# Per-node scalars of a gated graph layer: as extra moving columns of a matrix product instead of a product and transposes of their own

**Trace summary.** How to read it: one execution, slowest core, us unless ns; L and a number is a source line. 1 busy time by engine, 2 the same in 40 slices (tenths; PEclk the granted TensorE clock), 3 DMA queues, 4 the chain that set the end, 5 groups by cost and what they waited for, 6 DMA issues and landing times.

```text
span 2620.5 us, 63291 instructions
## 1 busy us (share of the span) xinstructions
PE 2558.4 (98%) x22097; PEld 2291.7 (87%) x22097; DVE 2007.6 (77%) x6629; ACT 1409.9 (54%) x3925; POOL 918.1 (35%) x988
## 2 busy tenths in 40 slices
PE   7999999999999999999999999999999999999996
PEld 7888888898888898888898888898888898888884
DVE  4477878877878877878877877877877777877875
ACT  2355555655555655555655555655655655654653
POOL 3233333343333343333343333343333343333331
PEclk8999999999999999999999999999999999999998
DMA  4000000000000000000000000000000000000000
GB/s 136 7 1 12 11 11 1 10 10 10 10 10 0 10 10 10 10 10 0 10 10 10 10 10 0 10 10 10 10 10 0 10 10 10 10 10 1 11 7 9
DMA packets 44490, 29.90 MB, mean 11 GB/s; under 512 B 21264, under 2 KB 44048, under 8 KB 44432
## 3 DMA queue, kind: packets, MB, share of 16 engines
q1 hardware_dynamic: 44432, 29.13, 3.8%
HBM read 20.73 MB, written 8.39 MB: 11 GB/s over the span
## 4 chain that ended last, share of the span: by engine, by line
PE 84%; ACT 4%; DVE 3%; issue 1%; POOL 0%; ACTq 0%; DVEq 0%; POOLq 0%
PE bank L474 21%; PE bank L476 19%; PE bank L475 19%; ACT arena L606 4%; PE bank L1451 4%; PE bank L531 3%; PE bank L540 3%; PE bank L463 3%; PE bank L1441 3%; PE bank L551 3%; PE bank L1431 2%; PE bank L1462 2%; DVE arena L690 1%; PE bank L1261 1%; DVE arena L647 0%
## 5 line engine op out<-in xcount | busy, mean ns | idle before, releaser
L405 POOL TENSOR_SCALAR l_ve<-l_mv 128x2 f32<-128x2 f32 x128 | 29.0, 226 | 1031.2 <-DVE l_mv L390 1030.9
L474 PE MATMUL bank<-arena_r 128*128 128x256 f32 x1024 | 303.3, 296 | 0.2
L1605 ACT ACTIVATE b<-b,s_sh 128x256 f32<-128x256 f32 x496 | 246.7, 502 | 88.4 <-DVE s_sh L647 88.3
L476 PE MATMUL bank<-arena_r 128*128 128x256 f32 x1024 | 289.0, 282 | 0.0
L475 PE MATMUL bank<-arena_r 128*128 128x256 f32 x1024 | 289.0, 282 | 0.0
L1885 POOL TENSOR_TENSOR arena_r<-a,arena_r 128x512 fp32r<-128x512 f32 x128 | 166.2, 1299 | 329.6 <-ACT arena_r L1541 329.5
L1880 POOL TENSOR_TENSOR arena_r<-a,arena_r 128x512 fp32r<-128x512 f32 x128 | 166.2, 1299 | 171.6 <-ACT arena_r L1547 171.5
L474 PEld LDWEIGHTS bank<-arena_r 128*128 128x128 f32 x1024 | 194.6, 190 | 22.8 <-issue 22.2
L1775 DVE SCALAR_TENSOR_TENSOR b<-bank,b 128x256 f32<-128x256 f32 x496 | 184.8, 421 | 30.9 <-ACT b L1605 25.7
L475 PEld LDWEIGHTS bank<-arena_r 128*128 128x128 f32 x1024 | 195.2, 191 | 0.0
L476 PEld LDWEIGHTS bank<-arena_r 128*128 128x128 f32 x1024 | 194.8, 190 | 0.0
(11 more groups left out here) (304 smaller groups left out, 9060.5 us busy)
## 6 DMA issues: line engine op xcount, KB each, us to landing
x_in<-in_x SPq DMA_DIRECT2D x32, 256.0 KB, 2.8
out<-x SPq DMA_DIRECT2D x32, 256.0 KB, 2.1
adj_a<-in_adj SPq DMA_DIRECT2D x32, 64.0 KB, 2.5
adj_b<-in_adj SPq DMA_DIRECT2D x32, 64.0 KB, 1.9
a<-in_L_gnn_W SPq DMA_DIRECT2D x4, 256.0 KB, 3.4
b<-in_L_gnn_A_w SPq DMA_DIRECT2D x1, 1024.0 KB, 7.8
arena<-in_L_gnn_attn SPq DMA_DIRECT2D x4, 256.0 KB, 7.1
g_b_wh<-in_L_gnn_bW SPq DMA_DIRECT2D x1, 512.0 KB, 8.4
```

Of the source, the lines that this page charges most:

```text
L474: pe.matmul(out, w[0], x[0], start=first, stop=False)
L476: return pe.matmul(out, w[1], x[0], start=False, stop=last)
L1605: last = act.activation(R.e[h // QUAD][:, n, it, :], R.e[h // QUAD][:, n, it, :], ACT.Exp, bias=S.sh[:, it, h:h + 1], scale=-1.0, accum_ou ...
```

**Timings so far.**

- time, median of 3: 2617.25 us
- profiled execution, its own time: 2622.45 us
- span of the profiled execution: 2620.5 us
- granted TensorE clock, mean: 0.991
- PE busy: 2558.4 us (98%), 22097 matmuls
- VectorE busy: 2007.6 us (77%)
- ScalarE busy: 1409.9 us (54%)
- GpSimd busy: 918.1 us (35%)
- chain that ended last: PE 84%, ScalarE 4%, VectorE 3%

**Computes.**

```python
Wh = jnp.einsum('bni,hoi->bhno', h, W) + bW[None, :, None, :]     # 4 heads
e = jnp.einsum('bhno,hop->bhnp', Wh, attn)
scores = jnp.einsum('bhnp,bhmp->bhnm', e, Wh)
A_mat = jnp.tanh(jnp.where(adj[:, None, :, :], scores, 0.0))
hp = jax.nn.relu(jnp.einsum('bhnm,bhmo->bhno', A_mat, Wh))
...
return hf * coeff + ha * (1.0 - coeff)
```

**Patch.** The prepared columns for c stand behind the 256 columns of the first head's weights, in one tile of 260 columns, high and low. Stage g_wh_0 moves 260 columns instead of 256 in each of its twelve matmuls; as two outputs of 260 columns exceed a bank of 512, the two halves of the nodes go to BA[1] and BA[2]. VectorE adds the biases out of both banks, and writes c with two small additions. The stages g_c and g_c_t are gone from PE, the copy of the rows from ScalarE and the reduction from VectorE; the stages that are left keep their order. g_wh_1 now waits for c as well. Beside it, some waits are added on loads of the masks and on the high half of the tanh values.

```diff
-        G.w_t = [split_sb(f"g_w_t{h}", [P, T, DIM]) for h in range(HG)]
+        G.w_tc = split_sb("g_w_tc", [P, T, DIM + HG])
+        G.w_t = [part(G.w_tc, slice(None), slice(None), slice(0, DIM))]
+        G.w_t += [split_sb(f"g_w_t{h}", [P, T, DIM]) for h in range(1, HG)]
+        G.w_c = part(G.w_tc, slice(None), slice(None), slice(DIM, DIM + HG))
...
+                    sp.wait_ge(A.mask.sem, A.mask.all(g - 1))
...
+                    sp.wait_ge(S.mask.sem, S.mask.all(g - 1))
...
             # PE, g_wh(g, h)
                 if h:
                     pe.wait_ge(G.wh_f.sem, G.wh_f.at(g, h))
-                pe_node_major(pe, BA[1], G.xt, G.w_t[h]).then_inc(G.wh_psum.sem, 1)
-
-            def g_c(g):
-                pe.wait_ge(G.x_t_sb.sem, G.x_t_sb.at(g))
-                for kc in range(T):
-                    for half in range(2):
-                        last = pe.matmul(BA[2][0:2 * HG, 0:NODES], G.w_c_rows[:, kc, :], G.xt[half][:, kc, :],
-                                         start=(kc == 0 and half == 0), stop=(kc == T - 1 and half == 1))
-                last.then_inc(G.c_psum.sem, 1)
-
-            def g_c_t(g):
-                pe.wait_ge(G.c_sb.sem, G.c_sb.at(g, 1))
-                for it in range(T):
-                    last = pe.transpose(BA[2][:, NODES + it * P:NODES + (it + 1) * P],
-                                        G.c_all[:, it * P:(it + 1) * P], C.ident[:, :])
-                last.then_inc(G.c_psum.sem, 1)
+                    pe.wait_ge(G.c_sb.sem, G.c_sb.at(g))
+                if h == 0:
+                    for it in range(T):
+                        for kc in range(T):
+                            last = pe_product(pe, BA[1 + it][:, 0:DIM + HG],
+                                              part(G.xt, slice(None), kc, slice(it * P, (it + 1) * P)),
+                                              part(G.w_tc, slice(None), kc), kc == 0, kc == T - 1)
+                    last.then_inc(G.wh_psum.sem, 1)
+                else:
+                    pe_node_major(pe, BA[1], G.xt, G.w_t[h]).then_inc(G.wh_psum.sem, 1)
...
             # ScalarE, g_a(g, h)
+                if h >= 2:
+                    act.wait_ge(G.p_psum.sem, G.p_psum.at(g, h - 1))
...
-                elif stage == "g_c":
-                    act.wait_ge(G.c_psum.sem, G.c_psum.at(g, 1))
-                    if later(g):
-                        act.wait_ge(G.ha_psum.sem, G.ha_psum.all(g - 1))
-                    act.activation(G.c_rows, BA[2][0:2 * HG, 0:NODES], ACT.Identity, bias=G.b_c[:, :]).then_inc(G.c_sb.sem, 1)
...
             # VectorE, g_wh(g, h)
+                elif h == 0 and later(g):
+                    dve.wait_ge(G.tanh.sem, G.tanh.all(g - 1))
                 for it in range(T):
-                    last = dve.tensor_tensor(G.whf[:, h % 2, it, :], BA[1][:, it * DIM:(it + 1) * DIM],
-                                             G.b_wh[:, h * DIM:(h + 1) * DIM], ALU.add)
+                    src = BA[1 + it][:, 0:DIM] if h == 0 else BA[1][:, it * DIM:(it + 1) * DIM]
+                    last = dve.tensor_tensor(G.whf[:, h % 2, it, :], src, G.b_wh[:, h * DIM:(h + 1) * DIM], ALU.add)
                 last.then_inc(G.wh_f.sem, 1)
+                if h == 0:
+                    for it in range(T):
+                        last = dve.tensor_tensor(G.c[:, it, :], BA[1 + it][:, DIM:DIM + HG], G.b_c[:, :], ALU.add)
+                    last.then_inc(G.c_sb.sem, 1)
...
-                elif stage == "g_c_t":
-                    dve.wait_ge(G.c_psum.sem, G.c_psum.all(g))
-                    if later(g):
-                        dve.wait_ge(G.tanh.sem, G.tanh.all(g - 1))
-                    halves = BA[2][:, NODES:].rearrange("p (t c) -> p t c", t=T)[:, :, 0:2 * HG].rearrange("p t (a h) -> p t h a", a=2)
-                    last = dve.reduce_sum(G.c[:, :, :], halves, AX_X)
-                    last.then_inc(G.c_sb.sem, 1)
```

More of the change, by code:

```diff
@@ L58 @@
         ("a_probs_3", 0), ("a_values_0", 0), ("a_values_1", 0), ("d_out", 2), ("a_out", 0), ("b_m", 1), ("b_k", 1),
-        ("b_q", 1), ("g_x_t", 0), ("g_adj_t", 0), ("b_sem", 1), ("g_wh_0", 0), ("g_c", 0), ("g_z_0", 0),
[6 rows of a table removed]
+        ("b_q", 1), ("g_x_t", 0), ("g_adj_t", 0), ("b_sem", 1), ("g_wh_0", 0), ("g_z_0", 0), ("g_wh_1", 0),
[5 rows of a table added]
     ],
@@ L75 @@
         ("a_exps_3", 1), ("d_o_copy", 3), ("a_probs_0", 1), ("a_probs_2", 1), ("b_x_t", 2), ("a_o_copy", 1),
-        ("g_x_t", 1), ("g_c", 1), ("b_q", 2), ("g_z_0", 1), ("b_k", 2), ("b_unit_t", 2), ("g_z_1", 1), ("g_wh_0", 1),
+        ("g_x_t", 1), ("b_q", 2), ("g_z_0", 1), ("b_k", 2), ("b_unit_t", 2), ("g_z_1", 1), ("g_wh_0", 1),
     ],
@@ L89 @@
         ("b_sem", 2), ("d_stats", 3), ("g_wh_0", 1), ("b_unit", 2), ("g_z_0", 1), ("d_norm_out", 3), ("g_adj_t", 1),
-        ("g_c_t", 1), ("g_wh_1", 1), ("g_z_1", 1), ("b_mask_0", 2), ("b_mask_1", 2), ("b_mask_2", 2), ("b_mask_3", 2),
-        ("g_a_0", 1), ("g_z_2", 1), ("b_cut_0", 2), ("b_cut_1", 2),
+        ("g_wh_1", 1), ("g_z_1", 1), ("b_mask_0", 2), ("b_mask_1", 2), ("b_mask_2", 2), ("b_mask_3", 2), ("g_a_0", 1),
+        ("g_z_2", 1), ("b_cut_0", 2), ("b_cut_1", 2),
     ],
@@ L104 @@
         ("a_values_0", 0), ("a_values_1", 0), ("w_col_qk", 0), ("a_out", 0), ("g_adj_t", 0), ("w_sem", 0),
-        ("w_col_w", 0), ("g_x_t", 0), ("g_z_0", 0), ("g_c", 0), ("g_wh_0", 0), ("g_c_t", 0), ("g_z_1", 0),
[3 rows of a table removed]
-        ("g_ha_3_1", 0), ("g_ha_3_0", 0), ("g_ha_t", 0), ("g_gate_x", 0), ("a_x_t", 1), ("g_gate", 0), ("a_k", 1),
-        ("a_q", 1), ("a_v", 1), ("a_scores_0", 1), ("b_x_t", 0), ("a_scores_1", 1), ("b_m", 0), ("b_k", 0),
-        ("a_probs_0", 1), ("a_probs_1", 1), ("a_probs_2", 1), ("a_probs_3", 1), ("a_values_0", 1), ("a_values_1", 1),
@@ L112 @@
-        ("b_q", 0), ("a_out", 1), ("b_sem", 0), ("g_adj_t", 1), ("b_unit_t", 0), ("b_scores_0", 0), ("g_x_t", 1),
[7 rows of a table removed]
-        ("g_ha_t", 1), ("a_x_t", 2), ("d_q", 0), ("g_gate_x", 1), ("d_scores_0", 0), ("g_gate", 1), ("d_v", 0),
[3 rows of a table removed]
-        ("a_out", 2), ("d_out", 0), ("b_sem", 1), ("b_m", 1), ("g_x_t", 2), ("b_q", 1), ("b_k", 1), ("g_c", 2),
[7 rows of a table removed]
-        ("g_hf", 2), ("g_ha_t", 2), ("g_gate_x", 2), ("d_x_t", 1), ("g_gate", 2), ("a_x_t", 3), ("d_k", 1),
-        ("d_q", 1), ("d_v", 1), ("d_scores_0", 1), ("d_scores_1", 1), ("a_v", 3), ("a_k", 3), ("a_q", 3),
@@ L134 @@
[L134 to L137, removed]
[6 rows of a table removed]
[4 rows of a table added]
+        ("g_ha_t", 0), ("g_gate_x", 0), ("a_x_t", 1), ("g_gate", 0), ("a_k", 1), ("a_q", 1), ("a_v", 1),
@@ new lines @@
+        ("a_scores_0", 1), ("b_x_t", 0), ("a_scores_1", 1), ("b_m", 0), ("b_k", 0), ("a_probs_0", 1),
+        ("a_probs_1", 1), ("a_probs_2", 1), ("a_probs_3", 1), ("a_values_0", 1), ("a_values_1", 1), ("b_q", 0),
+        ("a_out", 1), ("b_sem", 0), ("g_adj_t", 1), ("b_unit_t", 0), ("b_scores_0", 0), ("g_x_t", 1), ("g_wh_0", 1),
[6 rows of a table added]
+        ("d_x_t", 0), ("g_ha_3_1", 1), ("g_ha_3_0", 1), ("d_k", 0), ("g_ha_t", 1), ("a_x_t", 2), ("d_q", 0),
+        ("g_gate_x", 1), ("d_scores_0", 0), ("g_gate", 1), ("d_v", 0), ("a_q", 2), ("a_k", 2), ("d_scores_1", 0),
[3 rows of a table added]
@@ L144 @@
+        ("b_sem", 1), ("b_m", 1), ("g_x_t", 2), ("b_q", 1), ("b_k", 1), ("g_adj_t", 2), ("g_z_0", 2), ("g_wh_0", 2),
[6 rows of a table added]
+        ("g_ha_2_0", 2), ("g_ha_3_0", 2), ("g_hf", 2), ("g_ha_t", 2), ("g_gate_x", 2), ("d_x_t", 1), ("g_gate", 2),
+        ("a_x_t", 3), ("d_k", 1), ("d_q", 1), ("d_v", 1), ("d_scores_0", 1), ("d_scores_1", 1), ("a_v", 3),
[3 rows of a table added]
+        ("a_out", 3), ("b_m", 2), ("b_k", 2), ("b_sem", 2), ("g_x_t", 3), ("g_adj_t", 3), ("b_q", 2), ("g_wh_0", 3),
[6 rows of a table added]
     ],
@@ L147 @@
         ("w_qk", 0), ("a_exps_3", 0), ("a_probs_0", 0), ("a_probs_2", 0), ("a_o_copy", 0), ("w_sem", 0),
[3 rows of a table removed]
-        ("g_a_3", 0), ("g_p_3", 0), ("g_ha", 0), ("g_ha_t", 0), ("a_x_t", 1), ("g_gate", 0), ("a_k", 1), ("a_q", 1),
-        ("b_x_t", 0), ("a_exps_0", 1), ("a_exps_1", 1), ("a_exps_2", 1), ("a_exps_3", 1), ("a_probs_0", 1),
-        ("a_probs_2", 1), ("b_k", 0), ("a_o_copy", 1), ("b_q", 0), ("b_unit_t", 0), ("g_x_t", 1), ("b_exps_0", 0),
[5 rows of a table removed]
[L159 to L163, removed]
[3 rows of a table added]
+        ("g_p_3", 0), ("g_ha", 0), ("g_ha_t", 0), ("a_x_t", 1), ("g_gate", 0), ("a_k", 1), ("a_q", 1), ("b_x_t", 0),
+        ("a_exps_0", 1), ("a_exps_1", 1), ("a_exps_2", 1), ("a_exps_3", 1), ("a_probs_0", 1), ("a_probs_2", 1),
+        ("b_k", 0), ("a_o_copy", 1), ("b_q", 0), ("b_unit_t", 0), ("g_x_t", 1), ("b_exps_0", 0), ("b_exps_1", 0),
[5 rows of a table added]
+        ("a_x_t", 2), ("d_k", 0), ("d_q", 0), ("g_gate", 1), ("d_exps_0", 0), ("d_exps_1", 0), ("a_q", 2), ("a_k", 2),
```

(70 more changed lines are left out.)

**Outcome.** New time over old: 0.9983, so close to no change.

| | before | after |
|---|---|---|
| median, 20 runs each | 2619.99 us | 2615.65 us |
| ratio after / before | | 0.9983, 95% interval 0.9976 to 0.9990 |
| span of the profiled execution | 2620.5 us | 2613.5 us |
| PE matmuls | 22097 | 21905 |
| one graph of the loop (22 graphs, mean) | 78.330 us | 78.050 us |

What follows compares the result with a forecast made beforehand. PE, busy 98% of the span, was taken as the bound. Savings of 0.45 to 0.66 us a graph over 32 graphs meant 14.4 to 21.1 us, likeliest 2617.25 - 15.5, about 2601.8 us, between 2594 and 2610.

Steps and rivals of the forecast that it cites:

- the step that held all of PE's other work constant and counted the gain for all 32 graphs alike: Sum over PE: only stages the change touches were counted, 0.45 to 0.66 us a graph, 14.4 to 21.1 us in all.
- g_c: Four matmuls on PE ahead of g_z_0: removing them gives back their whole 0.47 us a graph, as all behind moves up.
- The four more columns: Twelve matmuls of g_wh_0 get four columns each: 48 more columns cost 0.02 us a graph, 0.7 us in all.
- the way to slower that was named: Matmuls of 260 columns run at the transposes' rate, 0.213 us each: 14.7 us slower, about 2632 us; chance of slower 0.04.
- The transposes: Two transposes of g_c_t between g_z_0 and g_z_1: their 0.21 us a graph mostly become PE waiting on ScalarE and VectorE.
- The new wait of the second head's product for c: On PE, g_wh_1 now waits for c; this can cost some hundredths of a us.

**Why the prediction was wrong in size.**

The forecast was 2601.8 us, 15.5 us less than before (2594 to 2610); measured were 4.3 us less, 2615.65 against 2619.99 us. Faster was right; the sum was not. What failed is the step that held all of PE's other work constant and counted the gain for all 32 graphs alike; the main cause is that the change moved other weight tiles in SBUF, and the matmuls that read them slowed.

**g_c, right.** The four matmuls with 8 stationary columns were put at 0.47 us a graph, and said to come back whole. The trace has 0.467 us gone.

**The four more columns, right.** 0.02 us a graph were forecast. The first head's product went from 1.436 to 1.466 us, 0.030 us. At 122 ns each and not 213, matmuls of 260 columns do not fall to the slower rate that was feared, so the way to slower that was named did not occur.

**The transposes, right.** The forecast was that their 0.21 us would mostly turn into a wait, as the second z needs the first one written by ScalarE and VectorE. From the first matmul of the second head's product to that of the second z it was 2.097 us before and 2.089 us after; with two transposes put back in that place of the changed kernel it was 2.091 us, and the kernel took 2615.40 us. Of the 0.21 us, 0.01 us came back. The new wait of the second head's product for c lies in the same stretch (0.20 us between two matmuls of a pitch of 0.12). Some hundredths were allowed for it; with 2.21 us from the first z's last matmul to the second z's first, before and after, it cost nothing.

**The term that was missing, and the step that failed: the pitch of untouched matmuls.** The sum put the change of every stage that the diff does not name at nothing, without a reason, and that was wrong. A tile of 260 columns in place of 256 moved the gated layer's other weight tiles by 64 bytes, and the matmuls that read them slowed: twelve of them without any wait took 1.428 us instead of 1.412, those of the first z 1.428 instead of 1.381, and over a graph of 78 us the same instructions cost 0.165 us more. This is the main cause of the small gain. With all other tiles put back at their old addresses, and the change otherwise whole, a graph took 77.870 us instead of 78.050 and the kernel 2610.95 us, ratio 0.9959 to before instead of 0.9983 (the intervals do not overlap); the loop of 27 graphs took 2104.7 us instead of 2109.4, which is 4.7 of the 11.2 us by which the gain fell short, the largest part. With the shift alone in the kernel before, it took 2624.59 us, ratio 1.0018, and a graph 0.16 us more. With the addresses held, the change takes 78.330 - 77.870 = 0.460 us off a graph, inside the 0.45 to 0.66 us that were forecast.

**A second term that was missing: the drain.** The drain is the stretch behind the loop, in which the last graphs leave the pipeline by tables of their own. The prediction looked at the order of work in the loop alone. In the tables for the last graphs VectorE makes the first head's additions, and with them c, late; the last graph's first scores wait 1.51 us for it. The stretch behind the loop went from 166.5 to 169.3 us. With VectorE's additions moved up three places there, the wait was gone and the stretch took 166.8 us. In the profile of the changed kernel the granted clock behind the wait is 0.54 for 3.7 us; in the profiles of two other kernels with the same wait it stays at 1.00. Counted from the end of the loop to one product of the last graph (the one that took 1.412 us above), the drain took 70.8 us before, 74.0 in the changed kernel, 72.4 and 72.5 in those two, and 71.4 with the additions moved: the wait costs 1.0 to 1.1 us, the low clock another 1.5 us in the one profile of three that has it, and the remaining 0.6 us has no cause shown.

**A third: the gain was counted for 32 graphs.** Only 27 pass through the loop; the others lie in the fill ahead of it and in the drain. In the fill the gain did not appear: from one product of the first graph to the same one of the third it took 158.8 us before, 159.4 after and 158.9 with the addresses put back, where two graphs at the forecast's 0.485 us less (15.5 / 32) should give 157.8. Why is not shown. Five graphs at 0.485 us are 2.4 us of the forecast.

The sum as it was, between the two profiled spans (2620.5 and 2613.5 us): in the 27 graphs of the loop 7.6 us less, where 13.1 were forecast, 2.3 us less ahead of it, 2.9 us more behind it, 7.0 us in all. The 2.3 us ahead of the loop are not to be credited to the change: of four kernels with the instructions of the one before, itself among them, two had a granted clock of 0.86 in the first 85 us and came to the loop at 337.1 and 338.0 us, two had 0.90 and came to it at 334.4 and 335.4 us; the changed kernel had 0.88 and 334.8 us. That differs between profiles of the same instructions, and is likely why the medians are 4.3 us apart and the two spans 7.0.

The Trainium skill, page "TensorE: Matmul & The Clock Gate", section "Back-to-back issue gap", has N / 2.4 + 2.5 ns at full clock as the gap of an isolated matmul of N columns, 109.2 ns for 256, and for a stream of weight loads and matmuls a measured 81 ns at 128 columns and 131 ns at 512. These traces of such a stream have 113.6 to 119.7 ns for 256 columns, by the place of the weight tiles: between the two figures for streams, and above the formula for the isolated one. The same page, section "Step-by-step: what each phase is for", says that the load of the next stationary tile takes no SBUF read bandwidth from the running matmul. The runs do not look into the ports, but they show that the pitch of a stream of loads and matmuls depends on the addresses of what is read.

What stays open: which property of the addresses counts, and of which tiles. What was moved were the weight tiles together with bias tiles beside them; no run moved one alone. Shifts of 32 and 64 bytes slowed the matmuls and one of 128 sped them up (those of 32 and 128 bytes with one run and one trace each); the weight tile is the moving operand in some of the products and the stationary one in others, and both kinds changed. It is not the tile's own address alone either: with the shift of 128 bytes the first head's product, whose tile had stayed, went from 1.436 to 1.397 us. Neither the changed kernel with its tiles 128 bytes further, nor one with both the old addresses and the new order in the drain, was tried.

**What to carry to other kernels.**

Where TensorE is the bound and its matmuls are short, a changed tile size is a change to every tile allocated behind it: hold the other addresses fixed when a change is timed, or its gain and a shift of a per cent in the pitch of the matmuls that read those tiles are measured as one number. Compare start to start over a stage in which nothing waits, before and after, before looking for waits. And a stage that takes over another one's result must be looked up in every table of the order, the drain's too, where what filled the gap in the loop can be missing.

**What the runs showed of the hardware that was not expected.**

Matmuls of 256 columns in fp32r with a full stationary tile, at a granted clock of 1.00 and without any wait, were 117.7 ns apart with the weight tiles at their first place, 119.7 ns 32 bytes higher, 119.0 ns 64 bytes higher, and 113.6 ns 128 bytes higher. Moving these tiles by 128 bytes in the kernel before, by allocating three small tiles ahead of them instead of behind, gave 2612.58 us in one run, beside a median of 2619.66 us.

A wait of PE of 1.51 us in the drain was followed by 3.7 us at a granted clock of 0.54, with matmuls 0.21 us apart, the level of 1.2 GHz. In the profiles of two other kernels the same wait, 1.50 and 1.52 us behind the same work, was followed by a granted clock of 1.00: 30 matmuls in 3.70 us instead of 18.

From the last matmul of the first z, over ScalarE and VectorE, to the first matmul of the second z it took 2.21 us in all eight kernels, whatever PE did in between.
